# Weighing attention values in one 32-bit product instead of two 16-bit parts

## The edit

The probabilities are no longer split. `vals` holds 32-bit values with 65 columns (64 values and one for the sum), and each 128 queries of a head are weighed by one matmul with the 32-bit probabilities as the loaded operand. The sums of a block then need two PSUM banks of four tiles instead of three, drained by one addition each, with the sum in the 65th column. GpSimd no longer makes `low` parts; it computes the null part and the division, each in one instruction for eight tiles, which ScalarE did in eight instructions each. Weighing follows the scores by four units.

```diff
-LAG = 6
+LAG = 4
-SUMS = 3
-SUM_TILES = (range(0, 3), range(3, 6), range(6, 8))
+SUMS = 4
...
-        vals = sb("vals", [P, NT, VS], F16)
+        vals = sb("vals", [P, NT, VW], F32)
...
-        low = carve(work, LRING, 512).bitcast(F16).rearrange("p r (e c) -> p r e c", e=2)
-        high = probs.bitcast(BF16).rearrange("p r e (c two) -> p r e c two", two=2)[:, :, :, :, 1]
...
 # gpsimd
-                def low_part(hp, k):
...
-                    pool.tensor_tensor(low[:, k % LRING, :, c0:512], probs[:, r, :, c0:512], high[:, r, :, c0:512],
-                                       ALU.subtract).then_inc(low_pool, 1)
+                def null_part(hp, i):
+                    m = (b * HP + hp) * NB + turn(i)
+                    pool.wait_ge(o_added, 2 * m + 2)
+                    pool.tensor_tensor(null_tmp[:, i % 2, :, :].rearrange("p (s e) d -> p s e d", e=2),
+                                       null_v[:, :].unsqueeze(1).unsqueeze(1).to_broadcast([P, 4, 2, VW]),
+                                       p_null[:, 4 * i:4 * i + 4, bass.ds(2 * hp, 2)].unsqueeze(3).to_broadcast([P, 4, 2, VW]),
+                                       ALU.mult).then_inc(null_ready, 1)
+
+                def store_o(hp, i):
+                    m = (b * HP + hp) * NB + turn(i)
+                    pool.wait_ge(o_rec, m + 1)
+                    pool.tensor_tensor(o_all[:, bass.ds(2 * hp, 2), 4 * i:4 * i + 4, :].rearrange("p e s d -> p s e d"),
+                                       o_sum[:, i % 2, :, 0:DH].rearrange("p (s e) d -> p s e d", e=2),
+                                       rec[:, i % 2, :].rearrange("p (s e) -> p s e", e=2).unsqueeze(3).to_broadcast([P, 4, 2, DH]),
+                                       ALU.mult).then_inc(o_stored, 1)
...
 # scalar: null_part and store_o, eight activations each, are taken out
...
 # vector, b_values: the second instruction (the low part of the values) is taken out
...
 # vector, drain
-                    dve.tensor_tensor(denom[:, i % 2, t0:t0 + n], acc[:, :, 2 * DH],
-                                      null_tmp[:, i % 2, t0:t0 + n, DH], ALU.add).then_inc(o_den, 1)
-                    dve.wait_ge(o_added, 3 * m + q + 6)
-                    dve.tensor_tensor(o_part[:, 0:n, :], acc[:, :, DH:2 * DH],
-                                      null_tmp[:, i % 2, t0:t0 + n, 0:DH], ALU.add).then_inc(o_low, 1)
...
-                    dve.tensor_tensor(o_sum[:, i % 2, t0:t0 + n, :], acc[:, :, 0:DH], o_part[:, 0:n, :],
+                    t0 = SUMS * q
+                    acc = ps[:, sum_bank(i, q), 0:SUMS * VW].rearrange("p (t d) -> p t d", d=VW)
+                    dve.tensor_tensor(o_sum[:, i % 2, t0:t0 + SUMS, :], acc, null_tmp[:, i % 2, t0:t0 + SUMS, :],
                                       ALU.add).then_inc(o_added, 1)
+                    if q:
+                        dve.wait_ge(o_added, 2 * m + 2 + 4)
+                        dve.reciprocal(rec[:, i % 2, :], o_sum[:, i % 2, :, DH]).then_inc(o_rec, 1)
...
 # tensor
-                def weigh(hp, k, q):
+                def weigh(hp, k):
...
-                    for part, parts in enumerate((high, low)):
...
+                    for q in range(2):
+                        tiles = [t for t in range(SUMS * q, SUMS * q + SUMS) if t // 2 >= j - 4 * i]
...
                         for t in tiles:
                             s, e = t // 2, t % 2
                             last = pe.matmul(
-                                ps[:, sum_bank(i, q), (t % SUMS) * VS:(t % SUMS + 1) * VS],
-                                parts[:, rings[part], e, s * P:(s + 1) * P], vals[:, j, :],
-                                start=(part == 0 and j == 0 and t % SUMS == 0),
-                                stop=(part == 1 and j == 4 * i + s), skip_group_check=True)
+                                ps[:, sum_bank(i, q), (t % SUMS) * VW:(t % SUMS + 1) * VW],
+                                probs[:, k % RING, e, s * P:(s + 1) * P], vals[:, j, :],
+                                start=(j == 0 and t % SUMS == 0), stop=(j == 4 * i + s), skip_group_check=True)
```

More of the change, by code:

```diff
@@ L45 @@
 VW = DH + 1
-VS = 2 * DH + 1
 EPS = 1e-5
@@ L66 @@
 RING = 10
-LRING = 8
 WORK = 16912
-LAG = 6
+LAG = 4
 PASSES = ((0, 0), (0, 1), (1, 0))
-DVE_LOW = (7, 11, 22, 27)
-POOL_LOW = tuple(k for k in range(NU) if k not in DVE_LOW)
-SUMS = 3
-SUM_TILES = (range(0, 3), range(3, 6), range(6, 8))
[L81 to L85, removed]
+SUMS = 4
+DRAINS = {UNITS.index((i, 4 * i + 1 + 2 * q)) + LAG + 1: (i, q) for i in BLOCKS for q in range(2)}
 def unit(k):
@@ L97, in sum_bank, with skewed @@
 def sum_bank(i, q):
-    return 4 + (SUMS * turn(i) + q) % 4
-def skewed(eng, n, stages, tail=None, after_first=None):
+    return 4 + (2 * turn(i) + q) % 4
+def skewed(eng, n, stages):
     top = max(lag for _, lag in stages)
@@ L110, in step @@
     def step(s, known):
-        for stage, lag in tail if tail and known and s >= n else stages:
+        for stage, lag in stages:
             if not known or 0 <= s - lag < n:
@@ L117, in skewed @@
             stage(s - lag, (s - lag) % 2)
-        if s == 0 and after_first:
-            after_first()
     with eng.Fori(0, (n - top) // 2) as i:
@@ L229, in build @@
         probs = carve(work, RING, 1024).rearrange("p r (e c) -> p r e c", e=2)
-        low = carve(work, LRING, 512).bitcast(F16).rearrange("p r (e c) -> p r e c", e=2)
-        high = probs.bitcast(BF16).rearrange("p r e (c two) -> p r e c two", two=2)[:, :, :, :, 1]
-        assert NU % RING == 0 and NU % LRING == 0
+        assert NU % RING == 0
+        cursor[0] += 4096
         null_tmp = carve(work, 2, 8 * VW).rearrange("p u (t d) -> p u t d", t=8)
-        o_part = carve(work, SUMS, DH)
-        o_sum = carve(work, 2, 8 * DH).rearrange("p u (t d) -> p u t d", t=8)
+        o_sum = carve(work, 2, 8 * VW).rearrange("p u (t d) -> p u t d", t=8)
         assert cursor[0] <= WORK
@@ L248, in build @@
         rinv = sb("rinv", [P, 2, H + 1], F32)
-        denom = sb("denom", [P, 2, 8], F32)
         rec = sb("rec", [P, 2, 8], F32)
@@ L348, in build @@
             "b_qn", "b_kn", "b_hi", "b_lo", "b_turned", "b_ca", "b_cd", "b_snd", "b_pn"))
[L349 to L352, removed]
+        tab_ld, scored, biased, expd, pv_done, summed, null_ready, o_added, o_rec, o_stored = (
+            sem(n) for n in ("tab_ld", "scored", "biased", "expd", "pv_done", "summed", "null_ready", "o_added",
+                             "o_rec", "o_stored"))
+        b_vals = sem("b_vals")
         c_high, c_low, c_T, c_Tc, c_z, c_st, c_mv, c_ve, c_rstd, c_zn, c_am, c_amx, c_rec, c_as, c_rs = (
@@ L436, in _ @@
         def _(pool):
-            for s, n in ((b_lo, 4), (c_xb, 2), (b_kn, 2)):
+            for s, n in ((b_lo, 4), (c_xb, 2), (b_kn, 2), (o_stored, 2)):
                 pool.sem_inc(s, n)
@@ L528, in _, with heads @@
                 skewed(pool, NT, [(b_low, 4), (b_power, 0)])
-                def low_part(hp, k):
[L531 to L536, removed]
-                    pool.tensor_tensor(low[:, k % LRING, :, c0:512], probs[:, r, :, c0:512], high[:, r, :, c0:512],
-                                       ALU.subtract).then_inc(low_pool, 1)
+                def null_part(hp, i):
[12 more added lines that the diff above has]
+                                       ALU.mult).then_inc(o_stored, 1)
+                def heads(hp, first):
+                    for n, i in enumerate(BLOCKS):
+                        null_part(hp, i)
+                        if n or not first:
+                            store_o(hp if n else hp - 1, BLOCKS[n - 1])
                 pool.wait_ge(b_pn, b + 1)
                 alone(pool)
-                with pool.Fori(0, HP) as hp:
-                    for k in POOL_LOW:
-                        low_part(hp, k)
+                heads(0, True)
+                with pool.Fori(1, HP) as hp:
+                    heads(hp, False)
+                store_o(HP - 1, BLOCKS[-1])
                 def o_lows(t, u):
@@ L622, in _ @@
             act.sem_inc(b_hi, 2)
-            act.sem_inc(o_stored, 2)
             act.sem_inc(c_Tc, 1)
@@ L692, in exps, with heads @@
                                    ).then_inc(expd, 1)
[L694 to L711, removed]
+                def heads(hp):
                     for k in range(NU):
                         exps(hp, k)
[L714 to L731, removed]
+                with act.Fori(0, HP) as hp:
+                    heads(hp)
+                act.wait_ge(o_stored, (b + 1) * HP * NB + 2)
                 def o_highs(t, u):
@@ L755, in store @@
                     act.dma_start(out[b, bass.ds((NT - 1 - t) * P, P), :], o_fin[:, u, :]).then_inc(c_out[u], 16)
-                skewed(act, NT, [(o_highs, 0), (c_turn, 1), (c_yturn, 4), (store, 7)], after_first=store_last)
+                skewed(act, NT, [(o_highs, 0), (c_turn, 1), (c_yturn, 4), (store, 7)])
             for u in range(2):
@@ L764, in _ @@
```

(74 more changed lines are left out.)

## The computation

```
xn = ln(x, g_norm);  q = xn @ Wq (16 heads of 64);  k, v = split(xn @ Wkv)    # one k and v for all heads
k, v = [null_k, k], [null_v, v]                       # one null position in front
q, k = l2norm(q) * q_scale, l2norm(k) * k_scale
sim  = einsum('bhid,bjd->bhij', q, k) * 8 + bias[h, i - j]     # null position: null_attn_bias[h]
attn = softmax(where(causal, -max, sim))
out  = ln(einsum('bhij,bjd->bhid', attn, v) @ Wout, g_out)
x + ternary_ffn(out)                                  # x_dq = round(out * 127/amax) / (127/amax);  x_dq @ w + bias
```

## Where the time went without the edit

| | before |
|---|---|
| median of 3 runs | 1716.4 us (1715.54 to 1716.42) |
| the profiled execution: own time, span | 1716.0 us, 1714.2 us |
| PE busy (TensorE matmuls) | 1584.5 us, 92% |
| PEld busy (TensorE weight loads) | 1074.9 us, 63% |
| DVE (VectorE), ACT (ScalarE), POOL (GpSimd) busy | 78%, 70%, 75% |
| chain that ended last | PE 67%, DVE 12%, issue 11% |
| of it the weighing, L1249 | 21% |

### Profiler output for the unedited kernel

One profiled execution on the slowest core, in us unless ns is written; L12 is line 12 of the kernel. 1 busy time (PEld: TensorE's weight loads), 2 busy tenths in 40 slices (PEclk: granted clock), 3 DMA queues, 4 the chain that ended last, 5 costly groups with the idle time before them and its releaser, 6 DMA issues.

```text
span 1714.2 us, 46435 instructions
## 1 busy us (share of the span) xinstructions
PE 1584.5 (92%) x15124; PEld 1074.9 (63%) x15124; DVE 1341.8 (78%) x2375; ACT 1200.3 (70%) x2234; POOL 1286.3 (75%) x891
## 2 busy tenths in 40 slices
PE   5977997999999999998996997999999999998998
PEld 2544564777777777775552555677777777776554
DVE  4446886888898888885885887788988888887687
ACT  4754776778778778777442777687787787788542
POOL 4652445999999999996551444899999999999453
PEclk9998998999999999998997998999999999999998
DMA  6001120111111201200122112021112012110022
GB/s 194 1 1 39 33 68 1 36 29 38 41 23 38 50 22 32 49 2 14 56 74 88 32 39 48 14 39 39 26 38 47 19 36 50 26 26 14 19 73 92
DMA packets 41304, 68.86 MB, mean 40 GB/s; under 512 B 8880, under 2 KB 9392, under 8 KB 41136
## 3 DMA queue, kind: packets, MB, share of 16 engines
q1 hardware_dynamic: 36512, 58.12, 14.0%
q10 hardware_dynamic: 4640, 8.54, 1.3%
HBM read 58.11 MB, written 8.54 MB: 39 GB/s over the span
## 4 chain that ended last, share of the span: by engine, by line
PE 67%; DVE 12%; issue 11%; ACT 2%; DVEq 1%; POOL 1%; ACTq 0%; POOLq 0%
PE ps L1249 21%; PE ps L1222 11%; PE ps L1186 10%; PE ps L1291 10%; PE ps L1225 10%; DVE work L995 5%; PE ps L1281 2%; DVE work L1023 2%; PE ps L1309 2%; DVE work L922 1%; DVE denom L1020 1%; DVE work L916 1%; PE ps L1197 0%; PE ps L1300 0%; ACT work L698 0%
## 5 line engine op out<-in xcount | busy, mean ns | idle before, releaser
L537 POOL TENSOR_TENSOR work<-work 128x1024 f16<-128x1024 f32 (+2 forms) x576 | 977.8, 1731 | 47.3 <-ACT work L691 44.6
L995 DVE SCALAR_TENSOR_TENSOR work<-ps,tab 128x1024 f32<-128x1024 f32 (+3 forms) x640 | 668.8, 1060 | 145.1 <-PE ps L1225 142.8
L691 ACT ACTIVATE work<-work 128x1024 f32<-128x1024 f32 (+3 forms) x640 | 578.2, 924 | 206.7 <-DVE work L995 201.8
L1249 PEld LDWEIGHTS ps<-vals,work 128*128 128x128 bf16 (+1 forms) x8704 | 545.3, 98 | 115.8 <-POOL work L537 2.2
L1249 PE MATMUL ps<-vals,work 128*128 128x129 f16 x8704 | 600.7, 221 | 1.8 <-POOL work L537 1.8
L1222 PE MATMUL ps<-qo,kT 128*128 128x512 f16 (+3 forms) x1280 | 343.5, 350 | 26.3 <-DVE work L995 15.7
L1225 PE MATMUL ps<-qo,kT 128*128 128x512 f16 (+3 forms) x1280 | 341.4, 348 | 0.0
L1225 PEld LDWEIGHTS ps<-qo,kT 128*128 128x128 f16 x1280 | 123.0, 98 | 117.0 <-issue 2.2
L1186 PE MATMUL ps<-wq,work 128*128 128x512 f16 x768 | 175.1, 385 | 16.0 <-DVE work L922 15.8
L1291 PE MATMUL ps<-wout,work 128*128 128x512 f16 x768 | 173.5, 383 | 0.0
L1186 PEld LDWEIGHTS ps<-wq,work 128*128 128x128 f16 x768 | 73.5, 99 | 107.6 <-issue 22.2
(11 more groups left out here) (142 smaller groups left out, 1595.7 us busy)
## 6 DMA issues: line engine op xcount, KB each, us to landing
tab<-bias_table SPq DMA_DIRECT2D x64, 512.0 KB, 4.7
work<-in_x SPq DMA_DIRECT2D x32, 256.0 KB, 2.6
tab<-in_x SPq DMA_DIRECT2D x32, 256.0 KB, 2.6
out_x<-work ACTq DMA_DIRECT2D x32, 256.0 KB, 2.0
work<-in_L_cond_Wq SPq DMA_DIRECT2D x1, 2048.0 KB, 9.3
work<-in_L_cond_Wout SPq DMA_DIRECT2D x2, 1024.0 KB, 10.3
qo<-in_L_cond_w SPq DMA_DIRECT2D x1, 1024.0 KB, 7.1
qo<-in_L_cond_b SPq DMA_DIRECT2D x2, 256.0 KB, 5.4
```

What stands on the lines that cost most here:

```text
L537: pool.tensor_tensor(low[:, k % LRING, :, c0:512], probs[:, r, :, c0:512], high[:, r, :, c0:512], ALU.subtract).then_inc(low_pool, 1)
L691: act.activation(probs[:, k % RING, :, c0:512], probs[:, k % RING, :, c0:512], ACT.Exp).then_inc(expd, 1)
L995: dve.scalar_tensor_tensor(out=probs[:, k % RING, :, c0:512], in0=ps[:, 2 * (k % 2):2 * (k % 2) + 2, c0:512], scalar=SCORE, in1=tab[:, :, ...
L1249: last = pe.matmul(ps[:, sum_bank(i, q), (t % SUMS) * VS:(t % SUMS + 1) * VS], parts[:, rings[part], e, s * P:(s + 1) * P], vals[:, j, :], ...
```

## On the chip

| | before | after |
|---|---|---|
| median | 1716.1 us | 2118.3 us (2117.3 to 2119.6, 4 runs) |
| span of the profiled execution | 1714.2 us | 2117.6 us |

A forecast was written before the change was run, and what follows sets the result against it. TensorE was taken to set the pace of the attention stages without a gap. From 1716 us, +390 for slower weighing, -35 for hidden loads and +10 for filling and draining gave about 2080 us, range 1905 to 2150.

The forecast's parts named there:

- two records, each with its own load: Weighing in the attention stages: each 32-bit matmul leaves two records with a weight load each, while matmuls halve to 4,352.
- The pair of 0.17 us: Existing 32-bit matmul of 64 columns, two records; if a weighing matmul cost the same 0.17 us, about 1915 us.
- 0.107 us a record: Weighing: 65 columns too few to hide each 128x128 32-bit load; 0.214 us a matmul, 1.7 us a full unit.
- The rival of a faster kernel: Weighing: 32-bit loads stream like 16-bit ones, 0.057 us a record; stages shrink some 50 us, 1665 us; faster: chance 0.04.
- The term that was mis-sized: Weighing on TensorE: slower records make a stage 702 us against 507, +390 us for both stages.
- The 35 us that it took off: Attention stages: one weight load per unit hides behind a score matmul, 640 x 0.054 = -35 us.
- the removed work of the other engines: GpSimd's splitting, ScalarE's null part and division, two VectorE additions: all beside TensorE, giving back only some 10 us.

## Looking back

### Why the prediction was right, and where its sum was off

**The cause.** The changed kernel takes 2118.3 us instead of 1716.1 because each weighing record has to load 128 columns of 32-bit probabilities, which takes 0.111 us, while the 65 value columns that stream against them need no more than 0.058. A full unit's sixteen records went from 0.92 to 1.73 us, and TensorE, which sets the pace of the attention stages, runs there with hardly a wait. Three runs show it. With 33 columns streamed instead of 65, sixteen records still took 1.71 us at the full clock. With 64 columns loaded instead of 128, records stood 0.058 us apart. With 16-bit operands in as many records of 65 columns (the lower halves of the probabilities left out), sixteen took 0.49 us and the kernel 1487.3 us. The operands recorded in the traces show a difference in the loads themselves: every 16-bit load reads its 128 columns as four runs of 32, every 128-column 32-bit load as one run of 128.

**Halving the matmuls did not halve the records.** The prediction read from the old kernel's few 32-bit matmuls that each leaves two records, each with its own load. The trace after has 8,704 weighing loads for 4,352 matmuls. This step was right and carries the rest: twice as long a step on as many records.

**The pair of 0.17 us was no price for a stream.** One 32-bit matmul of 64 columns already in the kernel took 0.17 us for its two records, which would have given 1915 us. The prediction took instead 0.107 us a record, since two 32-bit loads in a row started 0.11 us apart. In a stream both records wait for their loads: 16 records in 1.73 us make 0.22 us a matmul. The lone pair was shorter because its first load ran under the 512-column matmul ahead of it: it started 0.21 us before its own matmul, as this pair of the kernel before shows (start us, us, instruction):

```profile
151.72 0.19 PEld L1210 LDWEIGHTS ps<-work,flip 128*128 128x128 f32 x1
...
151.93 0.22 PE L1210 MATMUL ps<-work,flip 128*128 128x64 f32 x1
```

**The rival of a faster kernel had the wrong price.** The prediction's strongest way to a faster kernel, 32-bit loads at the pace of 16-bit ones, was priced at 0.057 us a record and 1665 us. That is the pace of 16-bit records with 129 columns; 16-bit loads against 65 columns ran at no more than 0.031 us, in a kernel of 1487.3 us. The 32-bit loads did not keep either pace.

The Trainium skill, page "TensorE: Matmul & The Clock Gate", section "LDWEIGHTS (loading the stationary operand)", puts a load at its column count divided by 1.2, in ns, by an estimate 107 ns for 128 columns, and says that the columns decide. For 32-bit operands this trace is near it with 0.111 us; the 0.058 us at half the columns is no more than a bound on the load, and 16-bit loads are faster than that, at most 0.031 us. The Trainium skill says on the same page, section "Weight-path perf modes — Fast Weight Load (FWL) and DoubleRow", that the fast load is on for 128 weights of a type other than FP32. The runs agree: 0.111 us with 32-bit operands, at most 0.031 with 16-bit ones.

**The term that was mis-sized.** The prediction forecast 2080 us, 38 below the measured time. Its step from one weighing record to the next, 0.107 us, measured 0.111. The 35 us that it took off, because one load per unit hides behind a score matmul, were right: the first load starts 0.22 us before its matmul, and the first record adds only about 0.06 us. So a full unit takes 15 x 0.111 us plus that 0.06, which is the 1.73 us measured and not the 1.66 that the sum had. Over the 28 full and 12 shorter units of each of 16 pairs of heads, the difference is some 40 us, which closes the gap.

**What the other engines gave back.** The prediction put the removed work of the other engines beside TensorE, and this held: GpSimd fell from 75% to 21% busy and ScalarE from 70% to 46%, and the time outside the attention stages stayed at 701 us. The weighing alone adds 27.5 us a pair of heads (58.6 against 31.1, from the lengths of the units in the chain of waits), 440 us in all. The stages grew by some 403. The 37 us between are what the old stages had over the sum of TensorE's work (weighing, and 29.5 us of scores a pair of heads): 22 us a stage, now about 3. Part of it is visible idle time: TensorE's records covered 496.6 us of 507 in the old stage and 706.3 of 709 in the new one; the rest, filling and draining around such waits, is not separated by any run. The prediction had called the old chain gapless, put this gain at only some 10 us, and then left the 10 us out of its sum. The sum held nevertheless, because it set a new stage added up without waits against an old one measured with them, so that the waits dropped out unnamed; the near hit does not rest on a right account of them.

**What was not a cause.** The null part and the division on GpSimd take 1.07 and 1.04 us a block, 64 times each, and TensorE's only wait for another engine's result after the first score of the first attention stage was one of 0.4 us, on VectorE.

### What to carry to other kernels

Before exchanging two 16-bit products for one 32-bit product, count records and the load of each, not matmuls: here both forms had 8,704 records, and the 32-bit load of 0.111 us came where 16-bit records were bound by their 129 columns at 0.057 (with 65 columns they ran at 0.031). With few streamed columns per loaded block, find which of load and stream sets the step, by the distance of the loads in the timeline. Work taken off engines that the pacing engine does not wait for pays only the waits that it had caused, here some 37 us against 440.

### What the runs showed beyond that

Streaming fewer columns made the kernel slower: with 33 columns in place of 65 it took 2253.6 us instead of 2118.3. Behind units that streamed 33 columns against each 128-column 32-bit load, the granted clock of TensorE fell to its lower level of 1.2 GHz in stretches. A pair of 512-column score matmuls took 0.85 us there instead of 0.43, twelve weighing records 2.40 us instead of 1.26, and the stretch from 680 to 704 us had a mean of 0.65, though TensorE's records covered all of its 24 us. With 65 columns the granted clock was 1.00 from 281 to 990 us. Only the number of streamed columns differed; why the clock fell is not shown.

Loads of another width than the running matmul's did not start ahead of it: with 64 loaded columns among score matmuls of 128, TensorE's loads sat idle before the first weighing load of most units (245 times in the first stage, 93.6 us in all), where the 128-column load starts 0.22 us early. This is read from one trace and was not tested by itself.
